# Where b2 stands in the load queue, and which engine scans expert 0's weights

### What does this kernel compute?

```python
x = x + tanh(g_xattn) * attention(layernorm(x), ctx_1024)      # 16 heads, 154 keys, 2 x 2048 queries
xf = layernorm(x).reshape(-1, 512)
scores = softmax(xf @ router_w + router_b)                      # 8 experts
G, idx = top_k(scores.T, 1024)                                  # each expert takes 1024 rows
h1 = relu(xf[idx] @ w1 + b1)                                    # w1: 8 x 512 x 2048
eo = h1 @ w2 + b2                                               # w2: 8 x 2048 x 512, b2: 8 x 512
x = x + tanh(g_ffn) * scatter_add(idx, eo * G)
```

### Which lines change?

b2's load moves behind all weight tiles of its expert and, in the experts 1 to 6, behind the first two scan loads. Expert 0's scan moves from VectorE to ScalarE, in another form: the sum of the absolute values of each row of a tile, which is a bound of the maximum too, written in place over the tile. Its loads go through six buffers (two more pairs of tiles each from `x_in` and `x_normed`, which the last queries have left), four sums in block 7, ten in the last period and two at the start of the experts' block. The steps that make expert 0's scale come two search rounds later.

```diff
--- before.py
+++ after.py
@@ -117,6 +117,12 @@
 
     flat = (io["w1"].rearrange("e d f -> (e d f)"), io["w2"].rearrange("e f d -> (e f d)"))[which]
     return flat.rearrange("(q x) -> q x", x=D * F // P)[bass.ds(e * P, P), :]
+
+
+def scan_weights(act, keep, n, tile):
+
+    act.activation(tile, tile, ACT.Abs, accum_out=keep["wmax"][:, n // SCANS, n % SCANS:n % SCANS + 1])\
+       .then_inc(keep["scan_free"], 1)
 
 
 def attention_block(nc, io, keep):
@@ -239,7 +245,11 @@
         outr = io["out"].rearrange("b s d -> (b s) d")
         xn2_d = io["xn2_d"]
         scan, wmax, s_scan, scan_free = keep["scan"], keep["wmax"], keep["s_scan"], keep["scan_free"]
+        s_scan0 = [sem(f"first_scan_in{k}") for k in range(4)]
         block = ctx.enter_context(nc.Block())
+
+        def flat_pair(tiles, k):
+            return tiles[:, 2 * k:2 * k + 2, :].rearrange("p t d -> p (t d)")
 
         def rows(dram, g):
 
@@ -271,8 +281,9 @@
         LATE = [1] * 9 + [2, 2] + [0] * 9
         EARLY = [0] * 12 + [2, 2, 2, 3, 3, 2, 2, 3]
 
-        SCAN_AT = {BLKS - 2: (12, 13, 15, 16, 17, 18, 19), BLKS - 1: (11, 12, 13, 14, 15, 16, 17, 18, 19)}
-        SCAN_LOADS = {BLKS - 2: (2, 0, 5), BLKS - 1: (2, 0, 7)}
+        SCAN_AT = {BLKS - 1: (11, 13, 15, 17), BLKS: (2, 3, 4, 5, 6, 7, 8, 9, 10, 11)}
+        scan_slots = (flat_pair(xin, 0), flat_pair(xin, 1), scan[:, 0, :], scan[:, 1, :], flat_pair(xn, 0), flat_pair(xn, 1))
+        scan_in = (s_scan0[0], s_scan0[1], s_scan[0], s_scan[1], s_scan0[2], s_scan0[3])
 
         def exists(g):
             return 0 <= g < BLKS
@@ -370,9 +381,13 @@
             def load_scans(count):
 
                 for n in islice(scan_loads, count):
-                    at_least(sp, scan_free, n - 1)
-                    sp.dma_start(scan[:, n % 2, :], weights_view(io, n // SCANS, 0)[:, n % SCANS * SCAN:(n % SCANS + 1) * SCAN])\
-                        .then_inc(s_scan[n % 2], 16)
+                    if n < len(scan_slots):
+                        sp.wait_ge(q_full, BLKS * TT)
+                    else:
+                        sp.wait_ge(scan_free, n + 1 - len(scan_slots))
+                    slot = n % len(scan_slots)
+                    sp.dma_start(scan_slots[slot], weights_view(io, n // SCANS, 0)[:, n % SCANS * SCAN:(n % SCANS + 1) * SCAN])\
+                        .then_inc(scan_in[slot], 16)
 
             load_rows(0)
             load(1)
@@ -388,18 +403,17 @@
                     load_rows(g)
                 if exists(g + 3):
                     load(g + 3)
-                scans = SCAN_LOADS.get(g, (0, 0, 0))
-                load_scans(scans[0])
+                load_scans({BLKS - 1: len(scan_slots), BLKS: 8}.get(g, 0))
                 if exists(g - 1):
                     store(g - 1)
-                load_scans(scans[1])
                 if exists(g + 1):
                     stack_maxima(g + 1)
-                load_scans(scans[2])
+                load_scans({BLKS: 2}.get(g, 0))
                 if exists(g - 1):
                     store_normed(g - 1)
                 if exists(g + 2):
                     stack_queries(g + 2)
+            load_scans(2)
             for k in range(2):
                 sp.wait_ge(s_x1st[k], 16 * (BLKS // 2))
             sp.wait_ge(s_xn2st, 16 * BLKS)
@@ -571,6 +585,10 @@
                         values_high(g, c - 1)
                     if i in QUERIES_AT and exists(g + 2):
                         queries_high(g + 2, QUERIES_AT.index(i))
+                    if i in SCAN_AT.get(g, ()):
+                        n = SCAN_AT[g].index(i) + (len(SCAN_AT[BLKS - 1]) if g == BLKS else 0)
+                        act.wait_ge(scan_in[n % len(scan_slots)], 16 * (n // len(scan_slots) + 1))
+                        scan_weights(act, keep, n, scan_slots[n % len(scan_slots)])
                     if i == MAXIMA_T_AT and exists(g + 1):
                         maxima(g + 1)
                     for t in range(TT):
@@ -837,11 +855,6 @@
                             query_stats(g + 2, 2 * STATS_AT.index(i) + t)
                         if i == STATS_AT[-1]:
                             query_moments(g + 2)
-                    if i in SCAN_AT.get(g, ()):
-                        n = sum(len(SCAN_AT[k]) for k in range(BLKS - 2, g)) + SCAN_AT[g].index(i)
-                        dve.wait_ge(s_scan[n % 2], 16 * (n // 2 + 1))
-                        dve.tensor_reduce(wmax[:, n // SCANS, n % SCANS:n % SCANS + 1], scan[:, n % 2, :], AX.X, ALU.max,
-                                          apply_absolute_value=True).then_inc(scan_free, 1)
                     if g == 0 and i == 2:
                         scale_power(2)
                     if g == 0 and i == 4:
@@ -1313,14 +1326,15 @@
                 scans = iter(range(2 * SCANS))
                 for c in range(FC):
                     load(e, c)
-                    if c == EARLY:
-                        load_b2(e)
                     if first and c == RING - 1:
                         for q in range(TT):
                             sp.wait_ge(s_first[q], 16)
                     if first and c >= 2 * LEAD + RING - 1:
                         for n in islice(scans, 2 if c == 2 * LEAD + RING - 1 else 1):
                             load_scan(e + 1, n)
+                for n in islice(scans, 0 if last or first else 2):
+                    load_scan(e + 1, n)
+                load_b2(e)
                 if not last:
                     for n in scans:
                         load_scan(e + 1, n)
@@ -1465,6 +1479,9 @@
             act.activation(tg[:, :], gate[:, :], ACT.Tanh).then_inc(tanh_done, 1)
             act.wait_ge(b1_full, 1)
             act.activation(b1t[:, :], pc[:, 0:E * FC], ACT.Copy).then_inc(b1_done, 1)
+            for k in range(2):
+                act.wait_ge(s_scan[k], 16 * 3)
+                scan_weights(act, keep, 2 * SCANS - 2 + k, scan[:, k, :])
             for c in range(2 * LEAD):
                 split_high(0, c, lead=0)
             for q in range(TT):
@@ -1570,9 +1587,8 @@
                             key[:, part, :].unsqueeze(1).broadcast_to([P, TRIES, NT // HALVES, E]),
                             cand.unsqueeze(2).broadcast_to([P, TRIES, NT // HALVES, E]),
                             ALU.is_ge).then_inc(mask_ready, 1)
-                    if done + n > 0:
-                        for step in islice(scale_steps, 3 if done + n in (2, 4) else 2):
-                            scale_step(0, step)
+                    for step in islice(scale_steps, {2: 1, 3: 3, 4: 2, 5: 2, 6: 2}.get(done + n, 0)):
+                        scale_step(0, step)
                     for piece in islice(first_low, int(done + n >= ROUNDS - 2 * FIRST)):
                         split_low_half(0, *divmod(piece, 2))
                     dve.wait_ge(counted, done + n + 1)
@@ -1711,7 +1727,7 @@
 
             def scan_weights(e, n):
 
-                dve.wait_ge(s_scan[n % 2], e * (SCANS * 16) + (n // 2 + 1) * 16)
+                dve.wait_ge(s_scan[n % 2], e * (SCANS * 16) + (n // 2 + 1 + 3 - SCANS) * 16)
                 dve.tensor_reduce(wmax[:, n // SCANS, n % SCANS:n % SCANS + 1], scan[:, n % 2, :], AX.X, ALU.max,
                                   apply_absolute_value=True).then_inc(scan_free, 1)
 
@@ -1797,9 +1813,9 @@
                                          try_mask[:, :, t:t + SUMS, :].rearrange("p m t e -> p m (t e)"),
                                          start=t == 0, stop=t == NT - SUMS)
                 done.then_inc(counted, 1)
-                if n == 1:
+                if n == 2:
                     scale_T(0)
-                if n == 3:
+                if n == 4:
                     scale_all(0)
             pe.wait_ge(mask_ready, HALVES * ROUNDS + 2)
             pe.matmul(pc[:, :], ones[:, :], flat_mask, start=True, stop=True).then_inc(counted, 1)
```

### What did one profiled run look like?

One profiled execution on the slowest core, in us unless ns is written; L12 is line 12 of the kernel. 1 busy time (PEld: TensorE's weight loads), 2 busy tenths in 40 slices (PEclk: granted clock), 3 DMA queues, 4 the chain that ended last, 5 costly groups with the idle time before them and its releaser, 6 DMA issues.

```text
span 2033.9 us, 28963 instructions
## 1 busy us (share of the span) xinstructions
PE 1796.2 (88%) x10281; PEld 878.4 (43%) x10282; DVE 1117.3 (55%) x2079; ACT 702.6 (35%) x1104; POOL 437.3 (22%) x391
## 2 busy tenths in 40 slices
PE   7678888886269998998999899989979998999997
PEld 4244544442234443443444344444434443444443
DVE  5687777753757455544645554464446455535222
ACT  2366666661123242233124213412331242234111
POOL 2166666661110102011010102101010101102011
PEclk8679999987579998999999899999989999999998
DMA  4423343443254516533352544246243515622011
GB/s 153 92 74 116 115 131 100 136 148 123 84 160 116 149 48 170 162 89 97 116 145 63 147 126 127 66 148 165 63 120 113 143 48 167 170 79 73 6 21 21
DMA packets 160859, 223.20 MB, mean 110 GB/s; under 512 B 18602, under 2 KB 96810, under 8 KB 160734
## 3 DMA queue, kind: packets, MB, share of 16 engines
q1 hardware_dynamic: 146398, 187.82, 30.7%
q0 software_dynamic: 14336, 33.56, 8.1%
HBM read 174.00 MB, written 33.55 MB: 102 GB/s over the span
## 4 chain that ended last, share of the span: by engine, by line
PE 63%; issue 4%; DMA 3%; SPq 1%; DVE 1%; POOL 1%; ACT 0%; DVEq 0%; ACTq 0%; POOLq 0%
PE p_results L1864 10%; PE p_results L1865 10%; PE p_results L1866 10%; PE p_hidden L1851 10%; PE p_hidden L1852 10%; PE p_hidden L1853 10%; DMA weights_scanned<-in_w 3%; PE p_tokens_T L1839 1%; DVE results L1709 1%; SPq L1298 1%; SPq L1295 0%; PE p_counts L1839 0%; PE p_counts L1819 0%; DVE hidden_hi L1681 0%; POOL out_rows L1373 0%
## 5 line engine op out<-in xcount | busy, mean ns | idle before, releaser
L1428 ACT ACTIVATE hidden<-p_hidden,b_scaled,relu_scale 128x512 f32<-128x512 f32 x256 | 198.6, 776 | 933.4 <-PE p_hidden L1853 933.4
L1681 DVE CAST hidden_hi<-hidden 128x512 f16<-128x512 f32 x256 | 109.5, 428 | 629.8 <-ACT hidden L1428 629.8
L1864 PE MATMUL p_results<-weights_hi,hidden_hi 128*128 128x512 f16 x1024 | 392.8, 384 | 57.4 <-DVE hidden_lo L1683 57.4
L1865 PE MATMUL p_results<-weights_lo,hidden_hi 128*128 128x512 f16 x1024 | 392.5, 383 | 0.0
L1866 PE MATMUL p_results<-weights_hi,hidden_lo 128*128 128x512 f16 x1024 | 392.1, 383 | 0.0
L1851 PE MATMUL p_hidden<-tokens_hi,weights_hi 128*128 128x512 f16 x1024 | 389.1, 380 | 1.7 <-DVE tokens_lo L1693 1.5
L1852 PE MATMUL p_hidden<-tokens_lo,weights_hi 128*128 128x512 f16 x1024 | 389.0, 380 | 0.0
L1853 PE MATMUL p_hidden<-tokens_hi,weights_lo 128*128 128x512 f16 x1024 | 388.9, 380 | 0.0
L1373 POOL DMA_INDIRECT out_rows<-results,index_scatter x64 | 108.1, 1689 | 824.5 <-ACT results L1440 809.8
L447 POOL TENSOR_TENSOR probs<-exps,probs 128x512 f16<-128x512 f32 x160 | 189.0, 1186 | 140.5 <-ACT probs L490 138.7
L1422 ACT ACTIVATE weights_hi<-weights_raw,weight_scales 128x512 f16<-128x512 f32 x256 | 169.3, 712 | 57.6 <-DMA weights_raw<-in_w 36.0
(11 more groups left out here) (287 smaller groups left out, 2102.3 us busy)
## 6 DMA issues: line engine op xcount, KB each, us to landing
weights_scanned<-in_w SPq DMA_DIRECT2D x128, 512.0 KB, 3.6
weights_raw<-in_w SPq DMA_DIRECT2D x256, 256.0 KB, 4.9
x_in<-in_x SPq DMA_DIRECT2D x8, 1024.0 KB, 5.2
x_rows<-in_x SPq DMA_DIRECT2D x8, 1024.0 KB, 6.2
q_stack<-q_hi SPq DMA_DIRECT2D x64, 128.0 KB, 3.3
out_rows<-x_rows SPq DMA_DIRECT2D x8, 1024.0 KB, 4.3
normed_rows<-x_normed SPq DMA_DIRECT2D x8, 1024.0 KB, 4.4
q_stack<-q_lo SPq DMA_DIRECT2D x32, 128.0 KB, 3.3
```

The costliest lines, as they stand in the source:

```text
L1428: act.activation(hf[:, s % 2, :], p1[:, s % 2, :], ACT.Relu, scale=relu_scale[:, bass.ds(e, 1)], bias=b1s[:, bass.ds(e * FC + s % FC, 1)]) ...
L1864: pe.matmul(py[:, t, :], hh[:, s % 2, tok], wh[:, c, D:2 * D], start=c == 0, stop=False)
L1865: pe.matmul(py[:, t, :], hh[:, s % 2, tok], wl[:, c, D:2 * D], start=False, stop=False)
```

### How long did it take before?

| | before |
|---|---|
| time, median of 3 | 2038.46 us (2037.1 to 2040.82) |
| profiled execution, its time / its span | 2035.81 / 2033.9 us |
| TensorE busy | 1796.2 us (88%) |
| VectorE busy | 1117.3 us (55%) |
| ScalarE busy | 702.6 us (35%) |
| DMA, of the chain that ended last | 3% of the span, on weights_scanned |
| ScalarE's split of weights, 128x512, mean of one | 712 ns |
| VectorE's scan reduction in the experts, 128x1024, mean of one | 1212 ns |

### What was predicted before the run?

The prediction took TensorE in the expert half to set the time. From 2038 us it subtracted 65 us in the experts (57 of stops, 8 of half rate) and 6 us in the attention: 1967 us, range 1952 to 1984.

### Faster or slower?

New time over old: 0.9569, so faster.

The changed kernel takes 1950.21 us (median of 4 runs, 1949.01 to 1951.63) against 2037.78 us for the kernel before: ratio 0.9569, 95% interval 0.9552 to 0.9585, 87.6 us less.

What follows compares the result with a forecast made beforehand.

Steps and rivals of the forecast that it cites:

- the six stops go: At six expert boundaries, TensorE's waits for hidden_lo, 57.4 us in all, would all vanish with b2 behind two scan loads.
- half rate costs 1.4 us a stop: Behind each expert-boundary stop, TensorE's matmuls take 0.43 us and not 0.22, costing about 1.4 us, 8 us over six.
- a net 6 us in the attention and nothing in the search: Attention gains 6 us net from VectorE's dropped reductions and load waits; the router's search, with two more sums, gains nothing.
- The price of a sum on ScalarE: Each of expert 0's sums on ScalarE takes about 1.3 us, estimated from the 0.71 us of a 512 wide copy.

### Why was the prediction wrong: both gains were there, and both were sized too small?

The forecast was 1967 us, between 1952 and 1984; the kernel took 1950.2. Direction and place were right, and so was the mechanism in the experts, where 70 us came and 65 were forecast; in the attention and search 13 to 16 us came and 6 were forecast, because waits that TensorE paid for were taken as hidden. The sum was 17 us short, and the range ended 2 us too high. Either miss alone would have left the time inside it, at about 1962 or 1957 us.

**The main cause of the outcome** is the place of b2's load in SyncE's queue. With it alone moved behind two scan loads the kernel took 1966.35 us against 2036.64, 70.3 of the 86.4 us. Before, SyncE's queue stood at b2 until the last results of the expert before were read; then b2, three weight tiles and two scan tiles (the second reading of the next expert's weights, for their bound) left one behind the other, with 255 to 284 GB/s from 949 to 964 us. VectorE, which works in program order, stood 12.6 us at the reduction of the first scan tile, with the low half of the hidden values behind it, and TensorE, which needs that half, stopped for 9.1 to 10.2 us, at six expert boundaries. The second of them in the kernel before:

```profile
945.39 0.33 SPq L1310 DMA_DIRECT2D b<-in_b  x1
946.05 0.38 SPq L1295 DMA_DIRECT2D weights_raw<-in_w  x1
...
961.82 1.22 DVE L1715 TENSOR_REDUCE weights_max_parts<-weights_scanned 128x1 f32<-128x1024 f32 x1 [12.60 <-DMA weights_scanned<-in_w]
...
963.40 0.69 DVE L1683 TENSOR_TENSOR hidden_lo<-hidden,hidden_hi 128x512 f16<-128x512 f32 x1
...
964.15 0.61 PE L1864 MATMUL p_results<-weights_hi,hidden_hi 128*128 128x512 f16 x1 [9.61 <-DVE hidden_lo L1683]
```

The Trainium skill, DMA: Bandwidth & Descriptors, Anatomy of one DMA — SWDGE (gpsimd) path, says of DMAs: "any semaphore wait happens on the issuing sequencer before dispatch". The trace agrees for SyncE's queue: it issues nothing between a weight load at 911.26 us and b2's at 945.39, and the next weight load leaves at 946.05.

**The step "the six stops go" held.** TensorE waited 57.4 us for hidden_lo before and not at all after. With b2's load alone moved, but only behind the weight tiles and still ahead of the scan loads, 6.0 us of stops were left and the time was 1972.33 us, 6.0 more than with it behind two scan loads. So short stops cost about their own length.

**The step "half rate costs 1.4 us a stop" was sized from one stop, with one of the shortest slow stretches behind it.** Behind the second stop 7 matmuls started up to 0.43 us apart and not 0.216; over the six stops it was 11, 7, 12, 7, 11 and 7, and they lost 2.3, 1.3, 2.5, 1.3, 2.2 and 1.3 us, 10.9 in all. Rows of the kernel before, TensorE in order of time, behind the third stop:

```profile
1146.18 0.61 PE L1864 MATMUL p_results<-weights_hi,hidden_hi 128*128 128x512 f16 x1 [9.47 <-DVE hidden_lo L1683]
1146.58 0.63 PE L1865 MATMUL p_results<-weights_lo,hidden_hi 128*128 128x512 f16 x1
...
1150.42 0.63 PE L1865 MATMUL p_results<-weights_lo,hidden_hi 128*128 128x512 f16 x1
1150.85 0.55 PE L1866 MATMUL p_results<-weights_hi,hidden_lo 128*128 128x512 f16 x1
1151.23 0.38 PE L1851 MATMUL p_hidden<-tokens_hi,weights_hi 128*128 128x512 f16 x1
```

Starts lie 0.43 us apart here, the lower of the clock's two levels (1.2 GHz), until 1150.85. From 1146.18 to 1151.23 are 5.05 us for twelve matmuls, where the full rate takes 2.59: 2.5 us lost. The windows of the kernel before show the granted clock around the second stop (columns: us, then busy time of TensorE, its weight loads, VectorE, ScalarE and GpSimd, then clock, DMA share, GB/s):

```profile
949.00:954.00 5.00, 5.00 (x25) 2.29 (x24) 0.22 (x1) 1.78 (x3) 3.20 (x2) 1.00 1.06 255
954.00:964.00 10.00, 0.55 (x3) 0.05 (x1) 2.15 (x3) 2.44 (x4) 2.00 (x2) 0.63 0.97 284
964.00:967.00 3.00, 2.85 (x8) 1.05 (x9) 2.97 (x6) 0.00 (x0) 0.00 (x0) 0.52 0.57 188
967.00:970.00 3.00, 3.00 (x15) 1.36 (x14) 3.00 (x4) 0.00 (x0) 0.00 (x0) 1.00 0.60 178
```

An expert took 182.4 us before, from mark to mark ((1752.1 - 657.8) / 6, starts of the copy of index_gather), and 170.8 after: 11.6 us a stop, of which 9.6 are the stop and 2.0 come with it, 1.8 of them in the slow matmuls: 12 us over six where 8 were forecast. The experts gave 71.1 us in the traces and 70.3 with b2's load alone moved, with 65 forecast.

**The step "a net 6 us in the attention and nothing in the search" failed; it was 13.2 us in the traces, 15.4 us when this half of the change was run alone, and 16.1 us between the kernel with b2's load alone moved and the changed one.** The forecast took VectorE's sixteen scan reductions and its waits for their loads together as running mostly beside waits of other engines. That holds for the reductions and not for the waits: they stood in program order in front of the values that TensorE needs next. The forecast also read the waits from 425 us on, 10.6 us in seven; from 402 us on they are 12.3 us in nine. TensorE's own wait at this place, from 402 to 480 us, in the kernel before and after:

```profile
PE p_transposed L1007 <- DVE router_logits L680: 9.9, 2, 7.3
PE p_transposed L1020 <- DVE router_logits L698: 0.4, 1, 0.4
```

The kernel before, VectorE and TensorE in order of time, at the end of block 7:

```profile
468.02 1.22 DVE L843 TENSOR_REDUCE weights_max_parts<-weights_scanned 128x1 f32<-128x1024 f32 x1 [1.56 <-DMA weights_scanned<-in_w]
...
470.73 1.22 DVE L843 TENSOR_REDUCE weights_max_parts<-weights_scanned 128x1 f32<-128x1024 f32 x1 [0.91 <-DMA weights_scanned<-in_w]
474.96 1.22 DVE L843 TENSOR_REDUCE weights_max_parts<-weights_scanned 128x1 f32<-128x1024 f32 x1 [3.02 <-DMA weights_scanned<-in_w]
...
476.33 0.42 DVE L647 TENSOR_TENSOR values<-p_values,recip_sum 128x256 f32<-128x256 f32 x1
...
477.00 1.09 PE L1007 MATMUL p_transposed<-identity,values 128*128 128x128 f32 x4 [7.35 <-DVE router_logits L680]
```

The same place in the kernel after:

```profile
467.79 0.42 DVE L665 TENSOR_TENSOR values<-p_values,recip_sum 128x256 f32<-128x256 f32 x1
...
468.49 0.63 PE L1020 MATMUL p_transposed<-identity,values 128*128 128x128 f32 x4 [0.38 <-DVE router_logits L698]
```

TensorE's idle time before the transposes falls from 7.35 to 0.38 us, and they come 8.5 us earlier (477.00 to 468.49). Behind the long stop the transposes and the projection ran at the lower clock, the four transposes in 1.09 us and not 0.63; the first residual addition follows at 482.87 us before, 5.9 us behind the transposes, and at 471.81 after, 3.3 us behind. That is 2.6 us more, and 11.1 us with the 8.5. Another 1.7 us are in the search. It takes 61.8 to 61.9 us in the three kernels whose scale steps come two rounds later, one of them without any sum on ScalarE, and 63.6 to 63.7 us in the five others. So this part goes with the later scale steps, though no run moved them alone.

**What of the attention's half did it** was the loads, not the engine. With b2's load moved and fourteen of the sixteen scan loads left out, while all sixteen reductions stayed on VectorE in the old places, the kernel took 1952.51 us, 13.8 below the 1966.35 with the loads. With these reductions shrunk to 16 columns too, it took 1951.23, 1.3 us less for 16.8 us less of VectorE's work. Without the loads VectorE had done all reductions early and stood ready for TensorE at the end of block 7:

```profile
461.58 2.33 DVE L844 TENSOR_REDUCE weights_max_parts<-weights_scanned 128x1 f32<-128x1024 f32 x2
464.38 0.21 DVE L646 RECIPROCAL recip_sum<-p_values 128x8 f32<-128x8 f32 x1 [0.47 <-PE p_values L944]
```

And with all loads made, but the reductions put back on VectorE in the new places and six buffers, it took 1950.65 us, the time of the changed kernel. Leaving loads out takes their 7 MB of traffic away as well; this last kernel has all of that traffic and reaches the same time, so traffic as such was not the cost. Leaving loads out also frees SyncE's queue, which stood 34.0 us at scan loads from 400 to 480 us; but in that stretch of the kernel before no engine waited for any load except VectorE for the scan tiles. Whether the six buffers or the later places do more was not tried apart.

**The price of a sum on ScalarE, forecast at about 1.3 us, held:** 1.23 us, of which 1.04 are the sum and 0.19 the reading of the accumulator. The Trainium skill, ScalarE: Activation LUTs, What ACT_TABLE_LOAD costs, gives 186 ns and 0.833 ns an element for one with immediate scale and bias, which is an estimate of 1.04 us at 1024 elements, and the medians of 1043 to 1046 ns in the trace agree. These sums cost nothing that a run shows: with the same work on VectorE in the same places the time is 1950.65 us, against 1950.21.

### What carries over to other kernels?

Order a load queue by the time at which each load's condition comes true, not by the time at which its data is first used: one small load with a late condition holds all that stands behind it, and then lets it go in one burst. The same holds for the instructions of one engine: a reduction that is not urgent, and whose tile may be late, must not stand before work that TensorE waits for. Here such waits of 12.3 us were worth 13.8 us, and 16.8 us of the reductions' own time only 1.3. And a stop of TensorE near 10 us was worth its length and about 2 us more here; take that second part from several stops, not from one.

### What did the runs show of the hardware that was not expected?

The matmuls behind stops of nearly the same length stayed at the lower clock for different times: 7 matmuls, 1.3 us lost, after a stop of 9.61 us; 12 matmuls, 2.5 us lost, after one of 9.47 us. After a stop of 1.99 us the next matmul ran at once in 0.39 us. And with b2's load behind the weight tiles, the first of two scan tiles of 512 KB, issued 0.8 us after b2 with no weight load in the 17 us ahead of it, was there after 6.6 us, where the median of one such load over the kernel is 3.6 us.
